# The last layer's slot-to-token table made on chip, its experts adding to x and scattering into the output

## The chip, the cores and the metric

The kernel runs on one core of one Trainium2 chip. A core has five engines with a queue each: PE (matrix products, with a row of its own, PEld, for loading weights), DVE (vector work), ACT (activations), POOL (general work, and the DMAs whose addresses come from a table in memory), and SP (the other DMAs here). They run on their own and meet at semaphores. The metric is the device time of one execution in microseconds, lower is better. Compared are medians of several runs; the profile is of one execution.

## The reference, cut to what matters

x has 4 x 1024 tokens of 256 numbers. Four parts add to it in turn: a latent attention, a mixture of 16 experts, a context attention, and a mixture of 8 experts. The change lies in the last one:

```python
def _L1_ffn_ref(x, Wg, W1, W2):                 # x is layer-normed ahead; T = 4096, E = 8, cap = 512
    logits = xt @ Wg
    probs = jax.nn.softmax(logits, axis=-1)
    pT = probs.T
    _, top_idx = jax.lax.top_k(pT, cap)
    sel = jnp.zeros((E, T), dtype=bool).at[jnp.arange(E)[:, None], top_idx].set(True)
    masked = jnp.where(sel, pT, -jnp.inf)
    assigned = sel.any(axis=0)
    tok2exp = jnp.where(assigned, jnp.argmax(masked, axis=0), jnp.argmax(pT, axis=0))
    weights = jnp.take_along_axis(probs, tok2exp[:, None], axis=1)[:, 0]
    out = jnp.zeros_like(xt)
    for e in range(E):
        gate = jnp.where(tok2exp == e, weights, 0.0)
        h = jax.nn.gelu(xt @ W1[e], approximate=False) @ W2[e]
        out = out + gate[:, None] * h
    return out.reshape(B, S, D)
...
x = x + _L1_ffn_ref(_layernorm(x, axis=-1), L1_ffn_Wg, L1_ffn_W1, L1_ffn_W2)
```

Each token goes to exactly one expert. Tokens are sorted by expert into tiles of 128 slots, each expert starting a new tile: at most 40 tiles (`T1`), so 5120 slots for 4096 tokens, and some slots stay empty.

## The kernel before, in words

x stays in SBUF all along (`x_sb`, 128 partitions by 32 tiles `TT` of 256 numbers; token t * 128 + p is on partition p). The kernel is a row of blocks. In a block each engine has its own program, and all engines meet at the block's end. The last layer is built from these:

- `normalise` (tag "d"): DVE takes means and variances of x, then for eight groups of four tiles writes the normalised rows into one of two buffers (L682), PE turns them, ACT and DVE split them into a high and a low half, and PE forms the logits of the router. SP stores each group's rows to HBM (L649), and DVE writes a buffer again only when its store has landed. Rows are gathered from there later.
- `route1`: softmax, a search of 30 steps for each expert's threshold (`search`, with the loading of the expert weights beside it), `take` for the ranks, and a last block in which DVE works out for each token the number of its slot (up to L2202): an expert's first tile times 128, plus the token's rank in the expert. PE forms three sums over all tokens in this block (L2207 to L2209).
- `sorted_experts`: POOL first makes the table that says which token sits in which slot. It writes zeros to a table in HBM (L2290), scatters the token numbers into it in 32 indirect DMAs of 128 words (L2293), waits for all, and reads the table back (L2296). Then it gathers the normalised rows of tile j into one of four buffers (L2301), waiting from the fifth tile on until PE has turned the tile four before. PE runs in a fixed order of steps: hidden layer of tile j+1, turning of the hidden values of j, turning of the rows of j+2, second layer of j-1. ACT does the Gelu and the high halves, DVE the low halves and the copy of the result (L2355), SP stores the result to a table of slots in HBM (L2311).
- `combine`: POOL gathers for each of the 32 token tiles the rows of the result table by slot (L1507), DVE multiplies by the router's weight and adds to x (L1544), and SP stores a megabyte of x to the output after each eight tiles (L1517).

The order of the work is the order written in each engine's program; waits are semaphore counts. A semaphore of a DMA rises by 16 when the whole transfer has landed.

Of the kernel before, what the change touches and what calls it, by code (L numbers as in the profile page):

```python
# [9 lines left out]
F32 = mybir.dt.float32  # L10
# [7 lines left out]
P = 128  # L18
# [589 lines left out]
def normalise(nc, x_sb, ident, xh, xl, rows, gate, E, logits, tag="", given=None):  # L608
# [5 lines left out]
    with ExitStack() as ctx:  # L614
# [14 lines left out]
        stored = [sem(f"ln_rows_stored{i}") for i in range(2)]  # L629
        gate_loaded, gate_hi, gate_lo = sem("gate_loaded"), sem("gate_hi"), sem("gate_lo")  # L630
# [9 lines left out]
        with nc.Block() as block:  # L640
            @block.sync
            def _(sp):
                if gate is not None:
                    sp.dma_start(g32[:, :, :], gate.rearrange("(k p) e -> p k e", p=P)).then_inc(gate_loaded, 16)
                if rows is not None:
# [4 lines left out]
                    for i in range(2):  # L650
                        sp.wait_ge(stored[i], 16 * (NG // 2))

# [255 lines left out]
def constants(nc, ctx):  # L908
# [6 lines left out]
           "keep_8": sb("keep_8", [P, 256]), "tile_no": sb("tile_no", [P, 64])}  # L915
    made = ctx.enter_context(nc.semaphore("constants_made"))
    with nc.Block() as block:
        @block.gpsimd
        def _(pool):
# [11 lines left out]
            pool.iota(cst["tile_no"][:, :], pattern=[[1, 64]], base=0, channel_multiplier=0, allow_small_or_imprecise_dtypes=True)  # L931
# [1171 lines left out]
def route1(nc, io, cst, logits, r, tile_expert, ws):  # L2103
# [3 lines left out]
    with ExitStack() as c1:  # L2107
# [33 lines left out]
        with ExitStack() as c2:  # L2141
# [12 lines left out]
            row = sb2("r1_slot_row", [P, TT], I32)  # L2154
            pq = [c2.enter_context(nc.psum_tensor(f"r1_p{i}", [P, 512], F32)) for i in range(3)]
            step_s, summed = (c2.enter_context(nc.semaphore(n)) for n in ("r1_slots_step", "r1_summed"))
            with nc.Block() as block:
                @block.vector
                def _(dve):
# [36 lines left out]
                    slot, scatter = r["slot"][:, 0, :], r["scatter"][:, 0, :]  # L2196
                    step.then(dve.tensor_copy(slot, m[:, :]))

                    step.then(dve.tensor_scalar(row[:, :], slot, P - 1, None, ALU.bitwise_and))
                    step.then(dve.tensor_scalar(row[:, :], row[:, :], T1, None, ALU.mult))  # L2200
                    step.then(dve.tensor_scalar(scatter, slot, P.bit_length() - 1, None, ALU.logical_shift_right))
                    step.then(dve.tensor_tensor(scatter, scatter, row[:, :], ALU.add))  # L2202

                @block.tensor
                def _(pe):
# [3 lines left out]
                    pe.matmul(pq[2][:, 0:W], cst["ones"][:, :], flat(one), start=True, stop=True).then_inc(summed, 1)  # L2209

# [37 lines left out]
def sorted_experts(nc, io, ident, cst, xn_rows, table, y_rows, r, tile_expert, ws, sw):  # L2248
# [3 lines left out]
    R = 4  # L2252
    with ExitStack() as ctx:
        sb = lambda n, s, d=F32: ctx.enter_context(nc.sbuf_tensor(n, s, d))
        sem = lambda n: ctx.enter_context(nc.semaphore(n))
        ids = sb("s_ids", [P, T1], I32)
        xr = sb("s_rows", [P, R, D])
# [5 lines left out]
        ys = sb("s_y", [P, R, D])  # L2263
        xb, yb, hb, tb = ([ctx.enter_context(nc.psum_tensor(f"s_{n}{i}", [P, 512], F32)) for i in range(2)] for n in ("x", "y", "h", "t"))
        zeroed, scattered, read = sw[0:3]
        gathered = sw[3:3 + R]
        stored = [sem(f"s_stored{i}") for i in range(R)]
# [4 lines left out]
        y_made, y_copied = sem("s_y_made"), sem("s_y_copied")  # L2272
# [14 lines left out]
        with nc.Block() as block:  # L2287
            @block.gpsimd
            def _(pool):
                pool.dma_start(table.rearrange("(p c) o -> p (c o)", p=P), cst["zero"][:, 0:T1]).then_inc(zeroed, 16)  # L2290
                pool.wait_ge(zeroed, 16)
                for t in range(TT):
                    pool.indirect_dma_start(out=table, out_offset=bass.IndirectOffsetOnAxis(ap=r["scatter"][:, 0, t:t + 1].bitcast(U32), axis=0),  # L2293
                                            in_=cst["token"][:, t:t + 1], in_offset=None).then_inc(scattered, 16)
                pool.wait_ge(scattered, 16 * TT)
                pool.dma_start(ids[:, :], table.rearrange("(p j) o -> p (j o)", p=P)).then_inc(read, 16)  # L2296
                pool.wait_ge(read, 16)
                for j in range(T1):
                    if j >= R:
                        pool.wait_ge(x_turned, j - R + 1)  # L2300
# [4 lines left out]
            def _(sp):  # L2305
# [7 lines left out]
                with sp.Fori(0, T1 // R) as i:  # L2313
                    for p in range(R):
                        put(i, p)
# [213 lines left out]
```

## Time and profile before

| What | us |
|---|---|
| median of 3 runs (lowest, highest) | 2952.42 (2946.83, 2954.3) |
| the profiled execution | 2956.2 |
| its span, first to last instruction | 2954.2 |
| PE, DVE, ACT, POOL busy in the span | 2275.3, 1919.4, 1191.5, 422.5 |
| last layer: from its layer norm (2515.1) to the end | 439.1 |
| of it, slot numbers ready to first gather of rows | 2683.9 to 2731.1 |
| of it, first gather to last copy of a result | 2731.1 to 2903.6 |
| of it, from there to the end | 2903.6 to 2954.2 |

Times of single instructions are given from the start of the span. Line numbers (L2301) are those of the kernel before. In a row of the timeline the words behind the arrow in square brackets say how long the engine was idle ahead of the instruction and what ended that. PE's clock has two levels, 1.2 and 2.4 GHz; the column PEclk gives the mean granted share of the higher one. Two tiles named alike but for a digit are shown under one name.

### The profile page before, as it was taken

How to read it: one execution, taken by the hardware profiler on the slowest of the kernel's cores; microseconds unless marked ns; L12 is line 12 of the kernel's file. 1: busy time of each engine (PE TensorE's matmuls, PEld its weight loads, DVE VectorE, ACT ScalarE, POOL GpSimd, SP SyncE). 2: the span in 40 equal slices, each digit the busy share in tenths (PEclk: the TensorE clock that was granted, in tenths of full speed). 3: DMA queues.
4: the chain of work that ended last, by engine and by line, in shares of the span. 5: the costliest groups of instructions: out<-in, count | busy, mean ns of one | idle time of the engine just before them, and what ended most of it. 6: DMA issues, size and time to landing. Idle time of an engine off the chain costs nothing. (4 is left out here: it accounts for less than half of the span.)

```text
span 2954.2 us, 39675 instructions
## 1 busy us (share of the span) xinstructions
PE 2275.3 (77%) x13078; PEld 1642.4 (56%) x13079; DVE 1919.4 (65%) x3491; ACT 1191.5 (40%) x2857; POOL 422.5 (14%) x425
## 2 busy tenths in 40 slices
PE   4899999999999995588597999961368878310892
PEld 3555555555555553477486999961244444210772
DVE  5788888787888876755533555546658887762333
ACT  2444444444444442311122555530267786310330
POOL 0000000000000000200262222216310000134224
PEclk8899999999999997788798999986579999655996
DMA  3476767676766674200003444424151220320224
GB/s 127 101 157 141 172 146 154 137 173 142 158 139 155 144 163 104 63 0 0 1 1 85 133 127 125 126 64 109 50 145 31 43 43 1 100 71 1 63 65 129
DMA packets 134855, 287.15 MB, mean 97 GB/s; under 512 B 29723, under 2 KB 70188, under 8 KB 134204
## 3 DMA queue, kind: packets, MB, share of 16 engines
q1 hardware_dynamic: 117095, 245.75, 34.4%
q0 software_dynamic: 15888, 38.99, 5.3%
q8 instruction: 77, 1.26, 0.2%
q10 hardware_dynamic: 1733, 0.64, 0.1%
q14 instruction: 62, 0.51, 0.1%
HBM read 88.97 MB, written 39.22 MB: 43 GB/s over the span
## 5 line engine op out<-in xcount | busy, mean ns | idle before, releaser
L503 ACT ACTIVATE probs<-tile,neg_max 128x1178 f32<-128x1178 f32 x256 | 318.6, 1245 | 486.7 <-DVE neg_max L551 486.7
L551 DVE TENSOR_REDUCE neg_max<-tile 128x1 f32<-128x1178 f32 x256 | 351.6, 1374 | 156.4 <-PE tile L365 156.1
L405 PE MATMUL out_acc<-probsT,v_pair 128*64 128x256 f32 (+1 forms) x2560 | 386.8, 402 | 26.0 <-DMA probsT<-probs_blocks 26.0
L560 DVE STREAM_TRANSPOSE probs_blocks<-probs 128x1152 f32<-128x1152 f32 x256 | 342.1, 1336 | 0.0
L364 PE MATMUL tile<-k_high_low,q_high_twice 128*128 128x512 f32 (+1 forms) x768 | 291.8, 380 | 9.0 <-ACT probs L503 6.7
L365 PE MATMUL tile<-k_high_low,q_low 128*128 128x512 f32 (+1 forms) x768 | 252.4, 359 | 0.0
L405 PEld LDWEIGHTS out_acc<-probsT,v_pair 128*64 128x64 f32 (+1 forms) x2560 | 142.9, 136 | 162.8 <-issue 86.6
L364 PEld LDWEIGHTS tile<-k_high_low,q_high_twice 128*128 128x128 f32 x768 | 145.8, 190 | 128.6 <-issue 100.2
L1874 ACT ACTIVATE c_exps<-c_s,c_neg_max 128x154 f32<-128x154 f32 x512 | 192.7, 407 | 19.7 <-DVE c_neg_max L1921 18.0
L921 POOL MEMSET ones<- 128x128 f32 x1 | 0.2, 204 | 1144.8 <-POOLq L311 1144.8
L365 PEld LDWEIGHTS tile<-k_high_low,q_low 128*128 128x128 f32 x768 | 147.3, 192 | 23.6 <-issue 0.2
L1040 PE MATMUL ex_h<-ex_x_hi,ex_w_hi 128*128 128x384 f32 (+1 forms) x512 | 159.4, 311 | 1.0 <-DVE ex_x_lo L1384 1.0
L1041 PE MATMUL ex_h<-ex_x_lo,ex_w_hi 128*128 128x384 f32 (+1 forms) x512 | 159.0, 311 | 0.0
L1042 PE MATMUL ex_h<-ex_x_hi,ex_w_lo 128*128 128x384 f32 (+1 forms) x512 | 159.0, 311 | 0.0
L1397 DVE TENSOR_TENSOR ex_gated<-ex_gated,ex_h 128x256 f32<-128x256 f32 (+1 forms) x128 | 62.4, 487 | 145.6 <-ACT ex_gated L1354 145.6
L1141 ACT ACTIVATE sh_gated<-sh_h 128x512 f32<-128x512 f32 x64 | 38.3, 598 | 283.8 <-PE sh_h L1042 283.8
L1040 PE MATMUL sh_h<-xT_hi,sh_w_hi 128*128 (+1 forms) x256 | 106.0, 414 | 46.6 <-PEq L959 29.3
L1998 PE MATMUL c_s<-keys_stack,q_stack 97*128 97x308 f32 (+1 forms) x256 | 75.0, 377 | 67.0 <-ACT c_exps L1874 48.0
L1354 ACT ACTIVATE ex_gated<-ex_h 128x256 f32<-128x256 f32 (+1 forms) x128 | 56.0, 438 | 166.9 <-PE ex_h L1042 166.9
L1921 DVE TENSOR_REDUCE c_neg_max<-c_s 128x4 f32<-128x616 f32 x128 | 100.9, 794 | 31.8 <-PE c_s L1998 31.8
L1874 ACT ACTIVATION_READ_ACCUMULATOR c_exps<-c_s,c_neg_max 128x1 f32 x512 | 115.1, 225 | 0.0
L1998 PEld LDWEIGHTS c_s<-keys_stack,q_stack 97*128 97x128 f32 x256 | 42.0, 203 | 127.5 <-ACT c_exps L1874 90.6
(411 smaller groups left out, 5526.7 us busy)
## 6 DMA issues: line engine op xcount, KB each, us to landing
probsT<-probs_blocks SPq DMA_DIRECT2D x768, 144.0 KB, 3.7
probsT<-probs_blocks SPq DMA_DIRECT2D x256, 160.0 KB, 3.0
ex_stage<-in_L_ffn_ew SPq DMA_DIRECT2D x48, 512.0 KB, 3.7
y_rows<-ex_y POOLq DMA_DIRECT2D x16, 640.0 KB, 3.2
q_stack<-q_hi SPq DMA_DIRECT2D x16, 512.0 KB, 8.3
w_stage<-in_L_ffn_W SPq DMA_DIRECT2D x16, 512.0 KB, 3.8
y_rows<-s_y SPq DMA_DIRECT2D x40, 128.0 KB, 1.7
x_sb<-in_x SPq DMA_DIRECT2D x4, 1024.0 KB, 12.4
```

What stands on the lines that cost most here:

```text
L364: pe.matmul(dst[:, a:a + n], qh[:, (t // 2) % 2, h, q], k1[:, par, h, a:a + n], start=True, stop=False)
L365: ins = pe.matmul(dst[:, a:a + n], ql[:, (t // 2) % 2, h, q], k1[:, par, h, a:a + n], start=False, stop=True)
L405: ins = pe.matmul(outp[h * DH:(h + 1) * DH, 0:256], v[0:rows(c), (t // 4) % 2, c, h * DH:(h + 1) * DH], pT[0:rows(c), t % 2, :, c, 2 * h:2 ...
L503: act.activation(probs[:, n % PROBS, 0:KEYS], tile[(5 * t + j) % 2][:, 0:KEYS], ACT.Exp, bias=neg_max[:, t % 2, j:j + 1], accum_out=sums[: ...
L551: dve.tensor_reduce(neg_max[:, t % 2, j:j + 1], tile[(5 * t + j) % 2][:, 0:KEYS], AX.X, ALU.max, negate=True).then_inc(maxed, 1)
L560: dve.transpose(pb[:, t % 2, :, 0:KC - 1, j, :].rearrange("p b c r -> p c b r"), probs[:, n % PROBS, 0:(KC - 1) * P].rearrange("p (c b r) ...
L1040: pe.matmul(out, w_hi, x_hi, start=first, stop=False)
L1041: pe.matmul(out, w_hi, x_lo, start=False, stop=False)
L1042: return pe.matmul(out, w_lo, x_hi, start=False, stop=last)
L1874: ins = act.activation(exps_sb[:, n, h, :], st[n % 2][:, h // 2, (h % 2) * S:(h % 2 + 1) * S], ACT.Exp, bias=neg[:, par, col], accum_out=s ...
L1921: dve.tensor_reduce(neg[:, par, n * 4:n * 4 + 4], st[n % 2][:, :, 0:2 * S].rearrange("p q (h s) -> p q h s", h=2), AX.X, ALU.max, negate=T ...
L1998: ins = pe.matmul(st[n % 2][:, q, 0:2 * S], qs[:, par, pair, n * P:(n + 1) * P], k, start=True, stop=True)
```

## The change

The slot-to-token table is made in `route1`, without HBM. Each token's slot number is cut into a low part (slot in the tile, 0 to 127) and a high part (tile, 0 to 39). DVE makes a one-hot row of each, multiplies the high one by the token's number plus one and by its weight, and PE sums the products of low and high one-hots over the 32 token tiles into one bank of PSUM. What comes out is, for each slot, the token plus one (0 for an empty slot) and its weight. DVE makes three tables of it: `ids` for the gather, `places` for the scatter (beyond the last row for an empty slot), and the slot's weight. The one-hots lie in x's own space in SBUF, since `normalise` now also stores x to HBM, in the second half of each normalised row. The gather fetches both halves, 2 KB a row, into eight buffers (also in x's space). DVE no longer copies the result: it multiplies it by the slot's weight and adds x, and POOL scatters the rows of the sum into the output, leaving out those beyond the last row. `combine` is no longer called for this layer.

```diff
@@ normalise
+                if beside is not None:
+                    o = beside.rearrange("(b t p) d -> b p t d", p=P, t=TB)
+                    for b in range(B):
+                        sp.dma_start(o[b], x_sb[:, b * TB:(b + 1) * TB, :]).then_inc(beside_stored, 16)
                 if rows is not None:
...
+                if beside is not None:
+                    sp.wait_ge(beside_stored, 16 * B)
@@ route1, last block, DVE
-                    slot, scatter = r["slot"][:, 0, :], r["scatter"][:, 0, :]
-                    step.then(dve.tensor_copy(slot, m[:, :]))
-                    step.then(dve.tensor_scalar(row[:, :], slot, P - 1, None, ALU.bitwise_and))
-                    step.then(dve.tensor_scalar(row[:, :], row[:, :], T1, None, ALU.mult))
-                    step.then(dve.tensor_scalar(scatter, slot, P.bit_length() - 1, None, ALU.logical_shift_right))
-                    step.then(dve.tensor_tensor(scatter, scatter, row[:, :], ALU.add))
+                    step.then(dve.tensor_copy(si[:, :], m[:, :]))
+                    step.done(dve.tensor_scalar(low[:, :], si[:, :], P - 1, None, ALU.bitwise_and))
+                    step.then(dve.tensor_scalar(high[:, :], si[:, :], P.bit_length() - 1, None, ALU.logical_shift_right))
...
+                    step.then(dve.tensor_tensor(high_hot, on_tiles(high_f[:, :]),
+                                                cst["tile_no"][:, 0:T1].rearrange("p (t a) -> p t a", t=1).broadcast_to([P, TT, T1]), ALU.is_equal))
+                    dve.tensor_tensor(carried[:, :, 0, :], high_hot, on_tiles(token_f[:, :]), ALU.mult)
+                    dve.tensor_tensor(carried[:, :, 1, :], high_hot, on_tiles(r["weight"][:, 0, :]), ALU.mult).then_inc(hot, 1)
+                    for c in range(HOT):
+                        ts = slice(c * (TT // HOT), (c + 1) * (TT // HOT))
...
+                        dve.tensor_tensor(low_hot[:, ts, :], low_f[:, ts].rearrange("p (t r) -> p t r", r=1).broadcast_to(shape),
+                                          cst["tile_no"][:, :].rearrange("p (t r) -> p t r", t=1).broadcast_to(shape), ALU.is_equal).then_inc(hot, 1)
+                    dve.wait_ge(inverted, 1)
...
+                    step.done(dve.tensor_scalar(empty[:, :], pq[3][:, 0:T1], 0.5, 2.0 * TOK, ALU.is_lt, ALU.mult))
+                    step.done(dve.tensor_scalar(ids[:, :], pq[3][:, 0:T1], -1.0, 0.0, ALU.add, ALU.max))
+                    step.then(dve.tensor_copy(slot_weight[:, :], pq[3][:, T1:2 * T1]))
+                    step.then(dve.scalar_tensor_tensor(out=places[:, :], in0=pq[3][:, 0:T1], scalar=-1.0, in1=empty[:, :], op0=ALU.add, op1=ALU.add))
@@ route1, last block, PE
+                    pe.wait_ge(hot, 1)
+                    for t in range(TT):
+                        if t % (TT // HOT) == 0:
+                            pe.wait_ge(hot, t // (TT // HOT) + 2)
+                        ins = pe.matmul(pq[3][:, 0:2 * T1], low_hot[:, t, :], carried[:, t].rearrange("p v a -> p (v a)"), start=t == 0, stop=t == TT - 1)
+                    ins.then_inc(inverted, 1)
@@ sorted_experts
-    R = 4
+    R, RO = 8, 4
...
+                for j in range(T1 + R):
                     if j >= R:
-                        pool.wait_ge(x_turned, j - R + 1)
-                    pool.indirect_dma_start(out=xr[:, j % R, :], out_offset=None, in_=xn_rows,
+                        pool.wait_ge(y_joined, j - R + 1)
+                    if j < T1:
+                        pool.indirect_dma_start(out=xr[:, j % R, :], out_offset=None, in_=both_rows,
+                                                in_offset=bass.IndirectOffsetOnAxis(ap=ids[:, j:j + 1].bitcast(U32), axis=0)).then_inc(gathered[j % R], 16)
+                    if j >= R:
+                        q = j - R
+                        pool.indirect_dma_start(out=rows, out_offset=bass.IndirectOffsetOnAxis(ap=places[:, q:q + 1].bitcast(U32), axis=0),
+                                                in_=ys[:, q % RO, :], in_offset=None, bounds_check=TOK - 1, oob_is_err=False).then_inc(stored[q % RO], 16)
...
-                        if not (isinstance(j, int) and j - 1 < R):
-                            dve.wait_ge(stored[q], (j - 1 - q) * (16 // R))
-                        dve.tensor_copy(ys[:, q, :], yb[q % 2][:, 0:D]).then_inc(y_copied, 1)
+                        if not (isinstance(j, int) and j - 1 < RO):
+                            dve.wait_ge(stored[o], (j - 1 - o) * (16 // RO))
+                        dve.scalar_tensor_tensor(out=ys[:, o, :], in0=yb[q % 2][:, 0:D], scalar=slot_weight[:, bass.ds(j - 1, 1)],
+                                                 in1=xr[:, q, D:2 * D], op0=ALU.mult, op1=ALU.add).then_inc(y_joined, 1)
@@ build
-            combine(nc, x_sb, y_rows, r["slot"], r["weight"], 1, "combine1", sw1, out=out)
+            sorted_experts(nc, io, ident, x_sb, both_rows, sorted_ids, tile_expert, ws, sw1, out)
```

What moves in the engines' queues is seen in three places. POOL first, from the end of the weights' loading to the end of the kernel. Before (`slot_token` is the table in HBM, `s_ids` its copy in SBUF, `s_rows` the buffers of the gathered rows):

```order
L2288 UNCONDITIONAL_BRANCH
L2290 DMA slot_token<-zero_ids 128x40
L2293 DMA slot_token<-token,r_slot_or_beyond 5120x1 x32
L2296 DMA s_ids<-slot_token 128x40
L2301 DMA s_rows<-xn_rows,s_ids 128x256 x40
L2287 UNCONDITIONAL_BRANCH
L1502 UNCONDITIONAL_BRANCH
L1507 DMA combine_rows<-y_rows,r_slot_or_zero 128x256 x32
```

And POOL at the same place of the changed kernel, whose own line numbers these are (`x_sb` now holds the gathered rows, `sorted_token` and `sorted_place` are the tables `ids` and `places`):

```order
L2324 UNCONDITIONAL_BRANCH
L2331 DMA x_sb<-xn_and_x_rows,sorted_token 128x512 x9
L2335 DMA out_x<-s_y,sorted_place 4096x256
L2331 DMA x_sb<-xn_and_x_rows,sorted_token 128x512
L2335 DMA out_x<-s_y,sorted_place 4096x256
...
L2331 DMA x_sb<-xn_and_x_rows,sorted_token 128x512
L2335 DMA out_x<-s_y,sorted_place 4096x256 x9
L2323 UNCONDITIONAL_BRANCH
```

The 34 transfers ahead of the first gather and the 32 gathers of the combine are gone; 40 scatters stand in turn with the gathers, each gather ahead of the scatter of the tile eight before.

DVE next, at the end of `route1`. Before, from the slot numbers to the experts' first instruction:

```order
L2195 TENSOR_REDUCE r_max<-r_rank 128x32
L2197 CAST r_slot_or_zero<-r_max 128x32
L2199 TENSOR_SCALAR r_slot_row<-r_slot_or_zero 128x32
L2200 TENSOR_SCALAR r_slot_row<-r_slot_row 128x32
L2201 TENSOR_SCALAR r_slot_or_beyond<-r_slot_or_zero 128x32
L2202 ISA r_slot_or_beyond<-r_slot_or_beyond,r_slot_row 128x64
L2157 UNCONDITIONAL_BRANCH
```

DVE there in the changed kernel, from the last of the small conversions on (`r_p` is the bank of PSUM that PE sums into; the one-hots are written to `x_sb`):

```order
L2216 TENSOR_SCALAR r_token_f<-r_token_f 128x32
L2219 TENSOR_TENSOR x_sb<-r_slot_high_f,tile_no 128x1280
L2221 TENSOR_TENSOR x_sb<-x_sb,r_token_f 128x32x40
L2222 TENSOR_TENSOR x_sb<-x_sb,r_slot_weight 128x32x40
L2226 TENSOR_TENSOR x_sb<-r_slot_low_f,tile_no 128x1024 x4
L2230 TENSOR_SCALAR r_empty<-r_p 128x40
L2231 TENSOR_SCALAR sorted_token<-r_p 128x40
L2232 COPY sorted_weight<-r_p 128x40
L2233 SCALAR_TENSOR_TENSOR sorted_place<-r_p,r_empty 128x40
L2171 UNCONDITIONAL_BRANCH
```

Five small operations have become seven, and behind them stand seven large ones and, past a wait for PE, four small ones.

SP last, in the layer norm. Before:

```order
L1829 UNCONDITIONAL_BRANCH
L641 UNCONDITIONAL_BRANCH
L644 DMA dgate<-in_L_ffn_Wg 128x2x8
L649 DMA xn_rows<-dln_rows 128x4x256 x8
L640 UNCONDITIONAL_BRANCH
```

And SP there in the changed kernel (`xn_and_x_rows` is the table whose rows hold both halves):

```order
L1836 UNCONDITIONAL_BRANCH
L642 UNCONDITIONAL_BRANCH
L645 DMA dgate<-in_L_ffn_Wg 128x2x8
L649 DMA xn_and_x_rows<-x_sb 128x8x256 x4
L654 DMA xn_and_x_rows<-dln_rows 128x4x256 x8
L641 UNCONDITIONAL_BRANCH
```

Four stores of x stand ahead of the eight row stores, with no wait of their own.

## Rows read from the trace of the kernel before

**Rows 1.** Stages: start:end, length, PE, PEld, DVE, ACT, POOL busy, PEclk, DMA.

```profile
2682.20:2731.05 48.85, 0.00 (x0) 0.00 (x0) 1.50 (x6) 0.00 (x0) 32.24 (x35) 0.50 0.02 1
2731.05:2903.60 172.55, 154.02 (x960) 131.63 (x960) 56.84 (x120) 56.26 (x121) 38.26 (x40) 0.96 0.20 60
2903.60:2954.20 50.60, 0.00 (x0) 0.00 (x0) 15.28 (x32) 0.00 (x0) 30.98 (x32) 0.54 0.54 169
```

**Rows 2.** The chain that ended last, its share of the span by line.

```profile
by line: POOL combine_rows L1507 0.6%; DMA combine_rows<-y_rows,r_slot_or_zero 0.5%; issue 0.2%; DVE x_sb L1544 0.1%; POOLq L1501 0.0%; PEldq L1501 0.0%
```

**Rows 3.** Timeline, slot numbers to first gather: start, length, engine, line.

```profile
2682.83 0.18 DVE L2197 CAST r_slot_or_zero<-r_max 128x32 int32<-128x32 f32 x1
...
2683.69 0.19 DVE L2202 CUSTOM_DVE_ANT_0 r_slot_or_beyond<-r_slot_or_beyond,r_slot_row 128x64 uint16<-128x64 uint16 x1
2684.83 0.60 POOL L2290 DMA_DIRECT2D slot_token<-zero_ids  x1 [61.61 <-POOLq L2157]
...
2688.23 0.98 POOL L2293 DMA_INDIRECT slot_token<-token,r_slot_or_beyond  x1 [0.30 <-issue]
...
2731.05 0.99 POOL L2301 DMA_INDIRECT s_rows<-xn_rows,s_ids  x1 [1.62 <-DMA s_ids<-slot_token]
```

**Rows 4.** Timeline of PE in the experts, two turnings seven tiles apart.

```profile
2751.79 0.38 PE L2391 MATMUL s_x<-ident,s_rows 128*128 128x128 f32 x2
...
2780.19 0.38 PE L2391 MATMUL s_x<-ident,s_rows 128*128 128x128 f32 x2
```

**Rows 5.** Timeline of the end: last copy, first gather, last add.

```profile
2903.14 0.42 DVE L2355 COPY s_y<-s_y 128x256 f32<-128x256 f32 x1 [1.39 <-PE s_y L2406]
...
2906.59 0.96 POOL L1507 DMA_INDIRECT combine_rows<-y_rows,r_slot_or_zero  x1 [27.47 <-PEq L1501]
...
2948.84 0.48 DVE L1544 SCALAR_TENSOR_TENSOR x_sb<-combine_rows,r_slot_weight,x_sb 128x256 f32<-128x256 f32 x1 [0.79 <-DMA combine_rows<-y_rows,r_slot_or_zero]
```

**Rows 6.** Groups by line: busy us, mean ns; last row: ns min/median/max.

```profile
L2183 DVE TENSOR_TENSOR r_past<-tile_no,r_tiles_upto 128x320 f32<-128x320 f32 x1 | 0.5, 493 | 0.0
L2345 DVE TENSOR_TENSOR s_g_lo<-s_t,s_g_hi 128x512 fp32r<-128x512 f32 x40 | 27.7, 692 | 105.3 <-ACT s_g_hi L2331 105.3
L1544 DVE SCALAR_TENSOR_TENSOR x_sb<-combine_rows,r_slot_weight,x_sb 128x256 f32<-128x256 f32 x32 | 15.3, 485 | 30.5 <-DMA combine_rows<-y_rows,r_slot_or_zero 30.5
L2301 POOL DMA_INDIRECT s_rows<-xn_rows,s_ids x40 | 38.3, 957 | 111.4 <-PE s_x L2391 108.6 <-DMA s_ids<-slot_token 1.6 <-issue 1.2
...
L1122 POOL DMA_INDIRECT slot_token<-token,slot_or_beyond x64: 966/970/1414, 1449.7 to 1536.2; - x64
```

**Rows 7.** Timeline of PE: FP32 products in `route1`, transposes in the layer norm.

```profile
2673.66 0.60 PE L2207 MATMUL r_p<-r_count,ones 128*128 128x8 f32 x2 [7.41 <-DVE r_count L2170]
2674.11 1.20 PE L2208 MATMUL r_p<-r_one_hot,before 128*128 128x256 f32 x2
2675.10 1.06 PE L2209 MATMUL r_p<-r_one_hot,ones 128*128 128x256 f32 x2
...
2531.29 3.67 PE L756 MATMUL dln_T<-ident,dln_rows 128*128 128x128 f32 x16 [17.17 <-DVE dln_rows L682]
...
2537.05 1.10 PE L756 MATMUL dln_T<-ident,dln_rows 128*128 128x128 f32 x8
```

**Rows 8.** DMA issues: queue, count, KB each, median us from issue to landing.

```profile
y_rows<-s_y SPq DMA_DIRECT2D x40, 128.0 KB, 1.7
x_sb<-in_x SPq DMA_DIRECT2D x4, 1024.0 KB, 12.4
...
out_x<-x_sb SPq DMA_DIRECT2D x4, 1024.0 KB, 4.9
```

**Rows 9.** Timeline of the layer norm: SP's issues and DVE's third group.

```profile
2515.13 0.40 SPq L644 DMA_DIRECT2D dgate<-in_L_ffn_Wg  x1
2531.26 19.03 SPq L649 DMA_DIRECT2D xn_rows<-dln_rows  x8
...
2535.62 1.38 DVE L682 TENSOR_SCALAR dln_rows<-x_sb,dln_mean_var,dln_inv 128x256 f32<-128x256 f32 x4
```

More of the change, by code:

```diff
@@ L605, with normalise @@
 NT0 = CAP0 // P
-def normalise(nc, x_sb, ident, xh, xl, rows, gate, E, logits, tag="", given=None):
+def normalise(nc, x_sb, ident, xh, xl, rows, gate, E, logits, tag="", given=None, beside=None):
     GT = 4
@@ L2100, with route1 @@
 SLOTS1 = T1 * P
-def route1(nc, io, cst, logits, r, tile_expert, ws):
+def route1(nc, io, cst, logits, r, tile_expert, ws, x_sb, sorted_ids):
     with ExitStack() as c1:
@@ new lines, in _ @@
+                    step.then(dve.tensor_copy(low_f[:, :], low[:, :]))
+                    step.done(dve.tensor_scalar(token_f[:, :], token_f[:, :], 1.0, None, ALU.add))
+                    on_tiles = lambda t: t.rearrange("p (t a) -> p t a", a=1).broadcast_to([P, TT, T1])
+                    step.then(dve.tensor_tensor(high_hot, on_tiles(high_f[:, :]),
+                                                cst["tile_no"][:, 0:T1].rearrange("p (t a) -> p t a", t=1).broadcast_to([P, TT, T1]), ALU.is_equal))
@@ L2262, in sorted_experts @@
         gl = sb("s_g_lo", [P, 2, H1], F32R)
-        ys = sb("s_y", [P, R, D])
+        ys = sb("s_y", [P, RO, D])
         xb, yb, hb, tb = ([ctx.enter_context(nc.psum_tensor(f"s_{n}{i}", [P, 512], F32)) for i in range(2)] for n in ("x", "y", "h", "t"))
-        zeroed, scattered, read = sw[0:3]
-        gathered = sw[3:3 + R]
-        stored = [sem(f"s_stored{i}") for i in range(R)]
+        gathered = sw[0:R]
+        stored = sw[R:R + RO]
         x_turned, x_hi, x_lo = sem("s_x_turned"), sem("s_x_hi_done"), sem("s_x_lo_done")
@@ L2289, in _ @@
             def _(pool):
[L2290 to L2295, printed above, removed]
@@ L2296, in _ @@
-                pool.dma_start(ids[:, :], table.rearrange("(p j) o -> p (j o)", p=P)).then_inc(read, 16)
-                pool.wait_ge(read, 16)
-                for j in range(T1):
-                    if j >= R:
-                        pool.wait_ge(x_turned, j - R + 1)
-                    pool.indirect_dma_start(out=xr[:, j % R, :], out_offset=None, in_=xn_rows,
-                                            in_offset=bass.IndirectOffsetOnAxis(ap=ids[:, j:j + 1].bitcast(U32), axis=0)).then_inc(gathered[j % R], 16)
@@ L2304, in _ @@
-            @block.sync
-            def _(sp):
-                y_t = y_rows.rearrange("(j p) d -> p j d", p=P)
-                def put(i, p):
-                    j = i * R + p
-                    sp.wait_ge(y_copied, j + 1)
-                    sp.dma_start(y_t[:, bass.ds(j, 1), :], ys[:, p:p + 1, :]).then_inc(stored[p], 16)
-                with sp.Fori(0, T1 // R) as i:
-                    for p in range(R):
-                        put(i, p)
-                for p in range(R):
-                    sp.wait_ge(stored[p], 16 * (T1 // R))
+                rows = out.rearrange("b n d -> (b n) d")
@@ L2319, in _ @@
+                for i in range(RO):
+                    pool.wait_ge(stored[i], 16 * (T1 // RO))
             @block.scalar
```

54 lines of the change are left out of this document (32 added, 22 removed).

## The prediction

> **What bounds the kernel now.** I read the stages first, then the chain of waits, then the queues. The stage view cuts the last layer at three points [rows 1]: 48.9 us in which PE is idle and only POOL works, 172.6 us in which PE is busy for 154.0, and 50.6 us in which PE is idle again. The chain of work that ended last lies wholly in the third stretch and is POOL issuing gathers [rows 2]. So the end is set by POOL, then PE, then POOL, one after the other, with nothing of one beside another.
>
> The timeline of the first stretch [rows 3] shows why. DVE finishes the slot numbers at 2683.88 (2683.69 + 0.19), POOL starts at 2684.83, and issues 32 scatters, each some 0.97 us long with 0.30 us of idle time ahead, before the first gather of the experts at 2731.05. In the second stretch two turnings of rows that are seven tiles apart start at 2751.79 and 2780.19 [rows 4]: 28.40 / 7 = 4.06 us a tile, with PE busy for most of it. In the third [rows 5] the last expert result is copied at 2903.14, POOL starts gathering again at 2906.59, the last add is at 2948.84, and the store of the output ends the span at 2954.2.
>
> **The first stretch after the change.** From 2682.83, where the conversion of the slot numbers starts [rows 3], the first gather is 48.2 us away. In its place:
> - seven small DVE operations on 32 elements. Five such fill 2682.83 to 2683.88, 0.21 us each: 7 x 0.21 = 1.5 us.
> - three products of 1280 elements. 320 elements take 0.493 us and 512 take 0.692 [rows 6], so 0.199 / 192 = 1.04 ns an element: 0.493 + 960 x 1.04 = 1.49 us each, 4.5 us.
> - the first of four low one-hots, 1024 elements: 0.493 + 704 x 1.04 = 1.23 us. PE starts behind it. The other three lie beside PE.
> - 32 FP32 products of 80 columns. One FP32 product stands as two instructions [rows 7], so 64 are due. Two of 8 columns start 0.45 us before the next product (2673.66 to 2674.11), two of 256 columns 0.99 us before it: 0.225 and 0.495 us each, at the granted clock of 0.50 of this stretch [rows 1], which is 1.2 GHz. On the line between them 80 columns cost 0.225 + 72 x 0.00109 = 0.30; if the loading of the weights hides the product, 0.225. I take 0.25. Sixteen transposes of the layer norm run in 3.67 us at the low level, and the next eight take 1.10 us, at 2.4 GHz [rows 7]. So I take 4 us at the low level (16 instructions) and 48 at half of 0.25: 4 + 6.0 = 10.0 us. The ends are 64 x 0.118 = 7.6 us (transposes at the high level: 1.10 less one of 0.27, over 7) and 64 x 0.30 = 19.2 (all at the low level, nothing hidden).
> - four DVE operations on 40 elements: 4 x 0.21 = 0.85 us, then 0.95 us until POOL runs its first instruction, as at 2683.88 to 2684.83.
>
> Sum 1.5 + 4.5 + 1.2 + 10.0 + 0.85 + 0.95 = 19.0 us for 48.2: 29.2 us saved, between 20 and 31.6.
>
> The Trainium skill has a rule against this step. TensorE: Matmul & The Clock Gate, Part 3, says that a weight load overlaps products in flight only when they use other row groups, and the section on LDWEIGHTS prices one at columns / 1.2 GHz: 107 ns for 128 columns. All products here use all rows. By that rule 64 loads, an estimate of 6.8 us from that page, stand bare, and the sum below would be some 69.6 us instead of 76.4. The trace neither confirms nor excludes it: a product of 8 columns costs 0.225 us with its load and 248 more columns add only 0.27 [rows 7], so that load and product hide each other in part at most.
>
> **The third stretch after the change.** The last copy becomes an add that reads PSUM and x (0.485 us as the add of the combine, 0.42 before [rows 5, 6]), ending at 2903.6. POOL has nothing else left, since the scatter of the tile before was released one add earlier, and issues the last scatter 0.15 us later. Its rows must land: a plain store of the same 128 KB lands 1.7 us after its issue [rows 8]; an issue on POOL is 0.96 us long. I take 2.7 us, between 1.7 and 4. End at 2906.5 instead of 2954.2: 47.7 us saved.
>
> **The experts.** Per tile POOL now issues a gather and a scatter, 2 x (0.957 + 0.30) = 2.5 us [rows 3, 6], under the 4.06 us of PE that cover it. If the cover went, each us above 4.06 would cost 40 us in all. The gather of tile j waits for the add of tile j-8. Behind it in POOL's queue stands that tile's scatter, and five tile periods, 18 us or more, lie between this wait and the turning that needs the rows. DVE's add waits for the scatter four tiles back, 16 us earlier; behind that wait stands the low half of the next tile, for which PE waits. Both covers are several times an issue and a landing. A scatter that drops rows out of bounds is already in the trace and is no longer than one that doesn't (970 ns in the middle [rows 6], 0.98 us [rows 3]). The add is 0.06 us longer and stands last in DVE's turn: nothing. The stores on SP go. The first gather moves 256 KB for 128: 1024 KB land in 4.9 us and 128 KB in 1.7 [rows 8], so 128 KB more cost 3.2 x 128 / 896 = 0.46 us, once. The later ones are hidden. For the start of the experts' products I count no gain from a warmer PE clock: PE idles some 5 us ahead of it, as it idles through the whole first stretch now.
>
> **The layer norm.** Four stores of x, 1 MB each, go to SP ahead of the eight row stores. They start at 2515.5, behind the gate's load; the first row store follows at 2531.26, and its landing is needed at 2535.62, where DVE writes its buffer again [rows 9]. Four loads of this size land 12.4 us after issue in the middle, though queued with the weights [rows 8]. At that pace all are down by about 2532, and the row store lands with 1 us to spare. Cost 0. If the four went one by one, at 4.9 us each, they would end at 2535.1 and the row store near 2538: 2.4 us.
>
> **Sum.** 29.2 + 47.7 - 0.5 - 0.0 = 76.4 us. The profiled span 2954.2 becomes 2877.8, and with the 2.0 us that lie around the span in that run (2956.2) 2879.8. The median of the runs is 2952.4, 3.8 below the profiled run: 2952.4 - 76.4 = 2876.0.
>
> **Rivals.**
> - *The weight loads stay bare and the clock low*: 19.2 us for the products instead of 10, 2885. For it: the granted clock of 0.50 in the stretch [rows 1]. Against: the transposes of rows 7, whose next row stands at the high level. The rule of the skill quoted above speaks for this rival.
> - *The x stores push the row stores*: +2.4 us, 2878.4. For it: one queue. Against: the loads of the same size at the start.
> - *PE stays at the high level into the experts*: the first two hidden products at half their time save about 3 us: 2873. For it: only some 5 us idle. Against: the middle stretch of today has a mean granted clock of 0.96 [rows 1], that is (1 - 0.96) x 172.6 / 0.5 = 14 us at the low level, behind an idle PE.
> - *Slower: the scatters land late and DVE's add waits for them.* The place is the wait on the scatter four tiles back. It decides from a landing of some 14 us after issue, and to eat the whole 76 us each tile must last 4.06 + 76.4 / 40 = 5.97 us, so a landing of about 22 us. At 6.2 us a tile the time would be 2876 + 40 x 2.14 = 2962. For it: 128 rows to scattered places in HBM, and two transfers a tile on POOL's queue. Against: every landing in the rows is under 13 us even with megabytes queued, and the longest issue of a scatter that drops rows is 1.41 us [rows 6].
>
> **How the numbers follow.** Forecast with its small errors 0.60 (2868 to 2884), bare loads 0.18, x stores 0.10, warm start 0.08, slower 0.02, and 0.02 for a gain that almost vanishes in a slower experts' loop without turning round (2952). The range 2866 to 2891 takes the first four: the products' upper end gives 2885.2, its lower end with a warm start 2870.6, and single runs lie 5.6 below and 1.9 above their median. About 0.3% (9 us) is what a measurement of this kernel can tell from no change. Faster 0.96, same 0.02, slower 0.02.
>
> **What would show it.** Right: one gap without PE work of 5 us, not 48, ahead of the first turned rows; 64 products in 8 to 19 us; tiles still 4.06 us apart; the span ending 3 us behind the last add, with no combine. Wrong: POOL's gathers waiting longer than the tile, DVE waiting on a scatter, the second group of the layer norm starting behind 2535.6, or PE idle before its rows land for a reason not in this list.

## The result and the profile after

| | before | changed |
|---|---|---|
| median, us | 2952.82 | 2886.77 |
| lowest to highest | 2946.83 to 2954.3 | 2885.03 to 2887.37 |
| ratio, 95% interval | | 0.9779, 0.9762 to 0.9796 |
| profiled span | 2954.2 | 2885.7 |

The changed kernel is 66 us faster. The forecast was 76.4 us and 2876.0; the measured time lies in the range, near its upper end.

The stage view of the changed kernel, cut where [rows 1] is cut (slot numbers to first gather, first gather to last add, from there to the end), with the same columns:

```profile
2680.20:2703.23 23.03, 13.91 (x64) 13.73 (x64) 11.01 (x19) 0.00 (x0) 0.00 (x1) 0.50 0.00 1
2703.23:2875.68 172.45, 153.25 (x960) 131.23 (x960) 59.04 (x120) 56.14 (x121) 78.09 (x79) 0.96 0.28 86
2875.68:2885.70 10.02, 0.00 (x0) 0.00 (x0) 0.00 (x1) 0.00 (x0) 0.98 (x1) 0.60 0.01 0
```

The first stretch went from 48.9 to 23.0 us and the third from 50.6 to 10.0; the second is as long as before, with twice the work on POOL in it (78.1 us against 38.3). What is odd is the third: one POOL instruction of 0.98 us in 10 us.

The timeline of the first stretch (answers [rows 3]), DVE, PE and POOL:

```profile
2680.83 0.18 DVE L2210 CAST r_slot_index<-r_max 128x32 int32<-128x32 f32 x1
...
2681.82 1.49 DVE L2219 TENSOR_TENSOR x_sb<-r_slot_high_f,tile_no 128x1280 f32<-128x1280 f32 x1
...
2686.16 4.62 DVE L2226 TENSOR_TENSOR x_sb<-r_slot_low_f,tile_no 128x1024 f32<-128x1024 f32 x4
2687.52 13.91 PE L2245 MATMUL r_p<-x_sb 128*128 128x80 f32 x64 [13.36 <-DVE x_sb L2226]
2701.47 0.20 DVE L2230 TENSOR_SCALAR r_empty<-r_p 128x40 f32<-128x40 f32 x1 [10.69 <-PE r_p L2245]
...
2703.23 1.00 POOL L2331 DMA_INDIRECT x_sb<-xn_and_x_rows,sorted_token  x1 [82.02 <-SPq L2323]
2706.55 0.69 PE L2414 MATMUL s_x<-ident,x_sb 128*128 128x128 f32 x2 [5.12 <-DMA x_sb<-xn_and_x_rows,sorted_token]
```

From the conversion of the slot numbers to the first gather are 22.4 us, 13.9 of them PE's 64 instructions, at the low clock from the first to the last (PEclk 0.50 in the stage's row). DVE waits 10.7 us for them.

The end (answers [rows 5]): the last add and the last scatter, and then the queue instructions at the end of the block (duration in ns as min/median/max, first and last start in us):

```profile
2875.20 0.48 DVE L2377 SCALAR_TENSOR_TENSOR s_y<-s_y,sorted_weight,x_sb 128x256 f32<-128x256 f32 x1 [1.32 <-PE s_y L2429]
2876.48 0.98 POOL L2335 DMA_INDIRECT out_x<-s_y,sorted_place  x1 [0.83 <-DVE s_y L2377]
```

```profile
L2323 POOLq COMPARE_BRANCH  x1: 33/33/33, 2878.7 to 2878.7; - x1
L2323 POOLq DRAIN  x1: 6585/6585/6585, 2878.8 to 2878.8; - x1
L2323 POOLq EVENT_SEMAPHORE  x2: 17/17/17, 2885.5 to 2885.5; - x2
```

POOL's wait for the scatters is over at 2878.7, 3.0 us behind the last add. Then POOL's queue drains for 6.59 us, and only then does POOL report to the others that the block is over. All other engines had drained by 2875.8. The page's chain of waits ends at the scatter and doesn't show this, since a drain is not counted as work.

### The profile page after: what moved, and what is told of

Same layout as the page of the kernel before. It is cut to its first block and busy times, and to the rows that moved or that the text cites. A ratio compares the mean times of both kernels' runs of the same rounds, so it can differ in the third digit from the quotient of the medians.

```text
span 2885.7 us, 39492 instructions
## 1 busy us (share of the span) xinstructions
PE 2283.3 (79%) x13142; PEld 1653.5 (57%) x13143; DVE 1914.4 (66%) x3472; ACT 1191.4 (41%) x2857; POOL 402.1 (14%) x399
## 5 line engine op out<-in xcount | busy, mean ns | idle before, releaser
L1148 ACT ACTIVATE sh_gated<-sh_h 128x512 f32<-128x512 f32 x64 | 38.3, 598 | 283.6 <-PE sh_h L1049 283.6
## 6 DMA issues: line engine op xcount, KB each, us to landing
x_sb<-in_x SPq DMA_DIRECT2D x4, 1024.0 KB, 12.4
```

## The experiments

Differences of 2 to 4 us are about the size of an interval here (0.0015 of the time, 4.4 us), so for these the stretches of the traces decide, and the medians are only given beside them.

**The drain at the end.** One word in the last block, and the same in the kernel before:

```diff
@@ sorted_experts
-        with nc.Block() as block:
+        with nc.Block(no_gpsimd_drain=True) as block:
```

> The changed kernel, with one difference: POOL's queue doesn't drain at the end of the last block (the block ends in a barrier of semaphores alone; all its scatters are still waited for). Theory: in the changed kernel the rows of the last scatter have landed at 2878.6, and POOL's drain of 6.59 us (2878.8 to 2885.4) is then all that the end waits for. Without it the span ends at about 2879.1, and the time falls by 6.6 us to about 2880.2. Rival: the drain only shows a wait that is there anyway (the scatters' descriptors are still being worked off, and the program can't end before that): no change, 2886.8. A third way: the drain is short work put off, and half of it comes back in the end of the program: 2883 to 2884.

Measured: 2880.92, ratio 0.9753 (0.9740 to 0.9767). From the first gather to the end of the span: 2877.9 - 2702.01 = 175.9 us, against 182.5 with the drain. The 6.6 us are gone, and nothing came back.

> The kernel before, with the same difference at the end of its last block (the combine). Theory: there the drain ended at 2950.2, 3.6 us ahead of the landing of the last megabyte of the output, which SP waits for, so it was hidden: no change, 2952.8 within 2. Rival: what a drain costs is paid wherever it stands: 5 to 7 us less, 2946 to 2948.

Measured: 2953.27, ratio 0.9996 (0.9987 to 1.0006): no change. The trace of before had the row all along, in queue rows of the combine's last stretch:

```profile
L1501 POOLq DRAIN  x1: 11057/11057/11057, 2939.1 to 2939.1; - x1
L1501 SPq COMPARE_BRANCH  x1: 38/38/38, 2953.8 to 2953.8; - x1
```

There the drain ended at 2939.1 + 11.06 = 2950.2, and SP waited for the last megabyte until 2953.8. The experts' block of before also had one (7.30 us from 2877.9, so until 2885.2); the last result was copied 18 us later. The change took the cover away. (A drain's start is when the queue reaches it; instructions before it may still be running.)

Is the drain work of its own, or the end of something that runs on beside POOL? A memset on POOL of space that nobody reads, between the last wait and the drain:

```diff
@@ sorted_experts, POOL
                 for i in range(RO):
                     pool.wait_ge(stored[i], 16 * (T1 // RO))
+                pool.memset(x_sb[:, 16:32, :], 0.0)
```

> The changed kernel with 3.6 to 3.8 us of work more on POOL (a memset of space that nobody reads) between the landing of the last scatter and POOL's drain. Theory: the drain is work of its own that begins when it is asked for: it takes 6.59 us again and the time grows by the memset, to 2890.5. Rival: it is the end of something that runs on beside POOL after the last transfer: the drain shrinks by as much as it starts later, to about 2.9 us, and the time stays 2886.8.

Measured: 2892.23, ratio 0.9789 (0.9774 to 0.9804).

```profile
2881.88 3.51 POOL L2339 MEMSET x_sb<- 128x4096 f32 x1 [1.26 <-DMA out_x<-s_y,sorted_place]
```

```profile
L2323 POOLq DRAIN  x1: 10123/10123/10123, 2881.9 to 2881.9; - x1
```

10.12 us less the memset's 3.51 is 6.61: the drain began behind the memset and was as long as ever. From the start of the last scatter to the end of the span it is 12.6 us instead of 9.2. So it is work of its own, paid when asked for.

**The products: columns, loads or clock?** Half the columns first:

```diff
@@ route1, DVE
-                    step.then(dve.tensor_copy(slot_weight[:, :], pq[3][:, T1:2 * T1]))
+                    step.then(dve.tensor_copy(slot_weight[:, :], pq[3][:, 0:T1]))
...
@@ route1, PE
-                        ins = pe.matmul(pq[3][:, 0:2 * T1], low_hot[:, t, :], carried[:, t].rearrange("p v a -> p (v a)"), ...)
+                        ins = pe.matmul(pq[3][:, 0:T1], low_hot[:, t, :], carried[:, t, 0, :], ...)
```

> The changed kernel with products of 40 columns instead of 80: the slots' weights are left out (the token's number stands in their place), so the output is another one. Theory: at 80 columns an instruction costs what the loading of 128 x 128 FP32 weights costs, and the columns are hidden: 64 times 0.217 again, 13.9 us, time 2886.8 within 1. Rival: the columns set it: 64 times 0.11, 7 us less, 2880; on the line that the prediction drew (0.225 at 8 columns, 0.30 at 80) 40 columns would be some 0.04 less each, 2.2 us less in all, 2884.5.

Measured: 2888.03, ratio 0.9775 (0.9760 to 0.9790). The timeline of PE:

```profile
2689.41 13.85 PE L2245 MATMUL r_p<-x_sb 128*128 128x40 f32 x64 [13.35 <-DVE x_sb L2226]
```

13.85 against 13.91 us, both at 1.2 GHz: of 80 columns the second 40 cost next to nothing. Then the clock: products that nobody reads, on PE while it waits for the one-hots, 16 in one run and 27 in the other.

```diff
@@ route1, PE
+                    for _ in range(16):
+                        pe.matmul(pq[4][:, 0:W], cst["ones"][:, :], flat(one), start=True, stop=True)
                     pe.wait_ge(hot, 1)
```

> The changed kernel, with 16 products more (of 256 columns, FP32, into a bank of PSUM that nobody reads) in the 13.4 us in which PE waits for the one-hots. Theory of the clock: the 64 products for the table took 13.9 us, 0.217 each, because the granted clock was 0.50 through all of them. After the added products it is at the high level, and the 64 take 0.118 to 0.13 each, 7.6 to 8.3 us: 5.6 to 6.3 us less; the experts' first products, which stood 10.8 us at the low level, may start at the high level too, for another 2 to 4 us. 2877 to 2881. Rival: what sets the 0.217 is not the clock but the loading of weights, and PE stays at the low level through it whatever came before: the 64 take 13.9 us again, 2886.8. Slower, 2888 to 2890, if the added products run behind 2687.5.

Measured: 2885.21, ratio 0.9768 (0.9754 to 0.9781), with the table's products at 13.91 us again.

> The changed kernel with 27 added products (256 columns, FP32) instead of the 16 of the run before, so that PE works until the table's products start. In that run the 16 took 8.32 us, so their later part ran at 0.23 each, the high level, then PE stood idle for 5.3 us, and the 64 products took 13.9 us again. Theory: the clock fell in those 5.3 us, and without the gap the 64 take 0.118 each, 7.6 us: the time falls by 6.3 us to 2880.5. Rival: products of 80 columns don't hold the high level, whatever stands ahead of them: the first few of the 64 at 0.118, the others at 0.217, 12 to 13.9 us in all, 2885 to 2887.

Measured: 2878.17, ratio 0.9748 (0.9732 to 0.9765). The stretches of both runs, first with 16 and then with 27 added products (columns as in [rows 1]):

```profile
2680.00:2683.90 3.90, 3.90 (x19) 3.09 (x17) 3.61 (x13) 0.00 (x0) 0.00 (x0) 1.00 0.00 0
...
2686.00:2688.00 2.00, 0.00 (x0) 0.00 (x0) 2.00 (x3) 0.00 (x0) 0.00 (x0) 1.00 0.00 0
2688.00:2689.00 1.00, 0.00 (x0) 0.00 (x0) 1.00 (x2) 0.00 (x0) 0.00 (x0) 0.67 0.00 0
2689.00:2703.00 14.00, 13.84 (x64) 13.73 (x64) 3.42 (x4) 0.00 (x0) 0.00 (x0) 0.50 0.00 1
```

```profile
2685.30 7.34 PE L2247 MATMUL r_p<-x_sb 128*128 128x80 f32 x64 [0.29 <-DVE x_sb L2226]
```

```profile
2685.00:2692.70 7.70, 7.35 (x65) 7.22 (x64) 3.58 (x5) 0.00 (x0) 0.00 (x0) 1.00 0.00 0
```

With 16 the clock was at the high level when they ended at 2683.9, PE stood idle for 5.3 us, the clock fell in the last of them, and the table's products ran at 1.2 GHz through and through. With 27 there were only 0.29 us of idle time, and the same 64 took 7.34 us, 0.115 each. From the first one-hot to the first gather: 14.8 instead of 21.4 us. So the 0.217 was the price at 1.2 GHz, and the lower bound of the prediction (7.6) is close to the price at 2.4.

Does the price hang on the number of loads? Products in the rounded format of the experts, with the weight in two halves, one instruction each instead of two:

```diff
@@ route1
+            spare = nc.alloc_sbuf_tensor_at("r1_one_hots", [P, TT * D], F32R, offset=start)
...
-                    dve.tensor_tensor(carried[:, :, 1, :], high_hot, on_tiles(r["weight"][:, 0, :]), ALU.mult).then_inc(hot, 1)
...
+                    dve.tensor_tensor(carried[:, :, 1, :], high_hot.bitcast(F32), on_tiles(weight_hi[:, :].bitcast(F32)), ALU.mult)
+                    dve.tensor_tensor(high_hot, high_hot.bitcast(F32), on_tiles(weight_lo[:, :].bitcast(F32)), ALU.mult).then_inc(hot, 1)
...
-                        ins = pe.matmul(pq[3][:, 0:2 * T1], ...)
+                        ins = pe.matmul(pq[3][:, 0:3 * T1], ...)
```

> The changed kernel with the table's products in the rounded format that the experts use: token, high half and low half of the weight in 120 columns, one instruction for a product instead of two, 32 in all. Theory: an instruction costs the loading of its weights, and a load in this format is shorter, so that DVE sets the end: 1.49 + 3 x 1.41 + 4.6 us of one-hots and the last eight products behind them, some 11.5 to 12 us from the first one-hot to the table instead of 19.6: 7.5 to 8 us less, 2879. If a load costs 0.217 in either format, PE ends 7 + 32 x 0.217 = 14 us after the start: 5.6 us less, 2881. Rival: no gain, because 120 columns at the low level and a wait for DVE eat it: 2885 to 2887.

Measured: 2879.27, ratio 0.9751 (0.9735 to 0.9767).

```profile
2687.18 7.05 PE L2250 MATMUL r_p<-r_one_hots 128*128 128x120 f32 x32 [14.76 <-DVE r_one_hots L2230]
```

32 instructions at 0.220 us: at 1.2 GHz the price of one is the same within 2% in either format, and with 40, 80 or 120 columns; half the instructions are half the time. So the theory of a shorter load in the rounded format fails. The first gather came 5.4 us sooner, as the expectation said for a load of 0.217 in either format.

The one-hots in eight parts (high and low one-hots and both products of four token tiles together), so that PE starts earlier:

```diff
@@ route1, DVE
-            HOT = 4
+            HOT = 8
...
+                    for c in range(HOT):
+                        step.done(dve.tensor_tensor(high_hot[:, ts, :], on_tiles(high_f), ..., ALU.is_equal))
```

> The changed kernel with the one-hots made in eight parts of four token tiles each (all three products and the low one-hot of a part together) instead of all high ones first. Theory: PE is what the table waits for, 13.9 us whenever it starts, so a start 3.9 us earlier (after 1.7 us of DVE's work instead of 5.6) is gained in full unless DVE falls behind (a part costs DVE some 1.7 us and PE 8 x 0.217 = 1.74): 2882.5 to 2884.5. Rival: smaller parts cost DVE so much more in waits that PE waits for each of them: no change, 2886.8, or 1 slower.

Measured: 2883.53, ratio 0.9767 (0.9751 to 0.9783). PE starts 1.45 us behind the first one-hot instead of 5.70, the 64 take 13.95 us, and the first gather comes 4.2 us sooner: gained in full.

**The start of the experts.** Five added products in the 4 us before the rows land:

```diff
@@ sorted_experts, PE
+                for _ in range(5):
+                    pe.matmul(yb[1][:, 0:2 * P], ident[:, :], x_sb[:, 31, :], start=True, stop=True)
                 all_steps(pe, step)
```

> The changed kernel with five added products (256 columns, FP32, into a bank of PSUM not in use yet) at the start of the experts' program on PE, in the 4 us before the first rows land. Theory: behind them the experts start at the high level; today they run 10.8 us at the low one, in which PE works some 8.7 us, half of which would go, less what ACT and DVE then take in its place: 2 to 4 us less, 2883 to 2885. Rival: the waits between the first steps let the clock fall again, or the added products end late: no change or up to 1 us slower, 2886.8 to 2888.

Measured: 2883.37, ratio 0.9768 (0.9752 to 0.9784). From the first turning of rows to the third: 6.8 us (2705.34 to 2712.13) instead of 9.9 (2706.55 to 2716.49), so 3.1 us.

**Together.** Two runs. First the drain left out at the end of three blocks; then that with parts and added products (17 and 7):

> The changed kernel without POOL's drain at the end of three blocks: the last one, the routed experts of the first layer (there POOL drains 7.99 us from 1971.5, and every other engine has arrived by 1967.6) and the combine of the first layer (POOL drains until 2083.8, DVE has arrived at 2081.9). Theory: a drain of POOL is paid in full wherever POOL has issued DMAs and arrives last at the end of a block: 6.6 + 8.0 + 1.9 = 16.5 us less, 2870.3 within 2. Rival: in the middle of the program a drain only takes the place of other work that POOL's first transfers of the next block then wait for: 6.6 us less and little more, 2878 to 2881.

Measured: 2880.58, ratio 0.9751 (0.9736 to 0.9765). The rival holds for the routed experts: the next block, in which semaphores are cleared, drains in its place.

```profile
L2452 POOLq DRAIN  x1: 7895/7895/7895, 1975.4 to 1975.4; - x1
```

From the last store of the routed experts to the first gather of the combine: 13.3 us, 13.5 before. The combine's moved on, too: the layer norm behind it, in which POOL's drain was 0.05 us, drains for 5.26 us from 2085.2. But DVE and others work there until 2114, so this one is covered, and the layer norm starts 0.85 us behind the combine's last add instead of 2.67. A drain that is left out is owed to the next one, and costs something only where that one has no cover.

> All that gained, together: no drain in three blocks, the one-hots in eight parts, 17 added products of 256 columns ahead of the table's products and 7 ahead of the experts. Theory: the parts add up where they don't meet: 16.5 us for the drains; from the first one-hot to the table 11.4 instead of 19.6 us, because with products of 0.114 DVE sets the pace (8 parts of 1.31 us and the last 8 products), so 8.2; the experts' start 3.4. 2886.8 - 28.1 = 2858.7, between 2855 and 2864. Rival: in parts, PE waits for DVE between them, the clock falls to the low level within the table's products, and they take 13.9 us from their start as in the run with parts alone; and if the clock is low, the 7 products ahead of the experts end late: 2886.8 - 16.5 - 3.2 = 2867, or 1 to 2 more.

Measured: 2872.76, ratio 0.9725 (0.9711 to 0.9738). The 8 drained us were still there, and the rival's clock came too:

```profile
2682.80:2684.10 1.30, 1.12 (x8) 0.97 (x8) 1.30 (x6) 0.00 (x0) 0.00 (x0) 1.00 0.06 13
2684.10:2685.00 0.90, 0.83 (x5) 0.83 (x5) 0.90 (x4) 0.00 (x0) 0.00 (x0) 0.65 0.00 0
...
2686.00:2694.00 8.00, 8.00 (x40) 8.00 (x40) 4.66 (x15) 0.00 (x0) 0.00 (x0) 0.50 0.00 0
```

The table's products began at the high level behind 0.95 us without work, and ran in groups of eight with 0.19 us between the first three; the clock fell between 2.6 and 3.5 us after their start. After the fall no gap was left, and the clock didn't rise again by the end of the 64, 9.5 us later. The seven added products ran mostly at the low level, too (6.07 us), and so the first turning came 5.3 us behind the first gather instead of 3.3.

So the last run took the plain one-hots, 27 added products without a gap, and no drain in the clearing block either:

```diff
@@ routed_experts, combine, sorted_experts, clear_semaphores
-        with nc.Block() as block:
+        with nc.Block(no_gpsimd_drain=True) as block:
...
@@ route1, PE
+                    for _ in range(27):
...
@@ sorted_experts, PE
+                for _ in range(7):
...
```

> The changed kernel with four things from the runs so far: no drain of POOL at the end of the last block, of the routed experts, of the combine of the first layer, and of the block of 0.8 us between those two in which semaphores are cleared (in the run without three drains the 7.99 us went from the first to this one, 7.90 us, so nothing was gained there); 27 added products ahead of the table's products, in one piece as in the run that kept the high level; 7 added products ahead of the experts. Theory: 6.6 for the last drain, 8 for the routed experts' once no drain follows it, 1.7 for the combine's (1981.3 to 2083.9 became 1984.2 to 2085.1), 6.6 for the table's products, 3.4 for the experts' start: 2886.8 - 26.3 = 2860.5, between 2857 and 2865. Rival: POOL's first transfers of the combine wait for what the drain did, so the 8 are paid there: 2868.5.

Measured: 2863.09, ratio 0.9694 (0.9681 to 0.9707), faster than both kernels. The timeline at the two places:

```profile
1966.11 0.53 POOL L1317 DMA_DIRECT2D y_rows<-ex_y  x1 [18.72 <-ACT ex_y L1348]
1971.49 1.00 POOL L1514 DMA_INDIRECT combine_rows<-y_rows,slot_or_zero  x1 [4.85 <-POOLq L2456]
```

```profile
2678.89 7.34 PE L2247 MATMUL r_p<-x_sb 128*128 128x80 f32 x64 [0.57 <-DVE x_sb L2226]
2687.44 3.26 PE L2445 MATMUL s_y<-x_sb,ident 128*128 128x256 f32 x14 [1.21 <-PEq L2171]
2691.39 0.44 PE L2416 MATMUL s_x<-ident,x_sb 128*128 128x128 f32 x2 [0.69 <-DMA x_sb<-xn_and_x_rows,sorted_token]
```

5.4 us between store and gather instead of 13.5, the table at the high level, and the experts start on it: 23.7 us less than the changed kernel, where the parts had summed to 26.3, within the range given. The drain has not vanished. It stands in the layer norm behind the combine, in the changed kernel and in this run:

```profile
L641 POOLq DRAIN  x1: 53/53/53, 2084.0 to 2084.0; - x1
```

```profile
L641 POOLq DRAIN  x1: 6098/6098/6098, 2072.3 to 2072.3; - x1
```

It ends at 2078.4, and DVE works on this layer norm beyond 2100: the drain is covered.

## Why the prediction was right, and where it missed

| term, us | predicted | measured |
|---|---|---|
| seven small operations | 1.5 | 0.99 |
| three products of 1280 elements | 4.5 | 4.34 |
| first low one-hot, until PE starts | 1.23 | 1.36 |
| 64 products | 10.0 (7.6 to 19.2) | 13.91 |
| four operations and POOL's start | 1.80 | 1.80 |
| slot numbers to first gather | 19.0 for 48.2 | 22.4 for 48.2 |
| first gather to first turning, longer by | 0.46 | 0.47 |
| experts, first turning to last result | no change | 0.6 less |
| layer norm | 0 | 0 |
| last result to the end | 3.4 for 51.1 | 10.5 for 51.1 |
| sum | -76.4 | -66.5 |

(Results count from the start of the last copy or add: 2903.14 to 2954.2, 2875.20 to 2885.7. The two medians differ by 66.05, the two profiled spans by 68.5. Of these, 2.3 us lie ahead of the last layer norm, where nothing was changed: its first transfer starts at 2515.13 and 2512.85.)

*The end* is the step that failed, by 7.1 us. "POOL has nothing else left ... Its rows must land ... End at 2906.5" was right up to the landing: the rows were down 2.9 to 3.0 us behind the end of the add, where it had 2.9 (POOL started 0.80 us behind the add, not 0.15, and the rows landed 2.2 us behind that instead of the 2.7 taken). But the block ends when POOL's queue has drained, and that is 6.59 us more. The prediction asked for what is late next once the combine is gone, and looked only at transfers and engines; the queue's rows of the same blocks had the answer. The Trainium skill (VectorE: DVE Perf Modes, The DRAIN you can't avoid) describes constant DRAINs of some 12 ns on all five engines as boilerplate of a kernel's preamble and postamble. Here, at the ends of blocks, POOL's drains are 34 to 53 ns where POOL had issued no DMA and its last instruction was over, and 5.45 to 7.99 us where the drain began behind the landing of DMAs that POOL had issued; the measurement decides.

That the time lies in the range all the same is luck as far as the end goes: the upper part of the range was drawn for the products, and no term and no rival stood for the drain. The two misses, 7.1 us at the end and 3.4 in the first stretch, went the same way and together fitted under it.

*The products* are a term that was mis-sized, by 3.9 us within its bounds. The error was the clock: taking the transposes of [rows 7] as the model, it let the clock rise after 16 instructions. It never rose. The price of one, "if the loading of the weights hides the product, 0.225", was the right end of the line: 0.217.

*The rival of bare loads* gave 2885, nearest to the 2886.8, but it isn't what happened: its 19.2 us were 13.9, and its time comes near because of the drain. Half of it holds, the clock. By the rule of the Trainium skill quoted in the prediction (TensorE: Matmul & The Clock Gate, Part 3) loads would stand bare, so 40 columns less would show. They didn't (13.85 against 13.91 us), and PEld is busy for 13.73 of the 13.91 us, beside PE; the measurement decides. (The ends of products are modelled in the profile, so the second figure alone proves little.) No run here tells a load that hides its product from a least time for an instruction. The Trainium skill (TensorE: Matmul & The Clock Gate, LDWEIGHTS) prices a load of 128 columns at 107 ns. The 0.115 us of an instruction at 2.4 GHz is near that; at 1.2 GHz the runs show 0.217.

*The experts* held: turnings seven tiles apart start at 2724.58 and 2752.81, 4.03 us a tile against 4.06 [rows 4]. The waits of DVE in this stretch (for, total, times, longest) show none for a scatter, so the rival of a slower kernel has nothing to stand on:

```profile
DVE s_g_lo L2366 <- ACT s_g_hi L2352: 102.2, 40, 4.7
DVE s_x_lo L2369 <- ACT s_x_hi L2357: 9.7, 2, 5.6
DVE s_y L2377 <- PE s_y L2429: 1.3, 1, 1.3
```

The landings are short, too (median):

```profile
x_sb<-xn_and_x_rows,sorted_token POOLq DMA_INDIRECT x40, 3.4
out_x<-s_y,sorted_place POOLq DMA_INDIRECT x40, 2.6
```

*PE at the high level into the experts* didn't happen, as the prediction held; the added products show that it would be worth 3.1 us, where that rival had 3.

*The layer norm* cost nothing. The rows that answer to [rows 9], and the landing of the stores of x:

```profile
2512.85 0.41 SPq L645 DMA_DIRECT2D dgate<-in_L_ffn_Wg  x1
...
2533.34 1.38 DVE L689 TENSOR_SCALAR dln_rows<-x_sb,dln_mean_var,dln_inv 128x256 f32<-128x256 f32 x4
```

```profile
xn_and_x_rows<-x_sb SPq DMA_DIRECT2D x4, 1024.0 KB, 8.5
```

The four land 8.5 us after issue in the middle, where the prediction took 12.4, and 11.6 at most; the last is issued at 2515.9, so all are down by 2527.5, ahead of the first row store's issue at 2528.99. DVE's third group starts 20.49 us behind the gate's load in both kernels (2533.34 - 2512.85 and 2535.62 - 2515.13).

## What to carry to other kernels

When an edit takes away the last stretch of a block, ask what each engine's queue still has to do there: a drain that stood under another engine's transfer becomes the end. Look for the queue's rows at the block's last line, since the chain of waits doesn't show them. Leaving a drain out moves it to the next block that drains, so look there for other engines' work that covers it. And price products with fresh weights by the instruction and by the clock that the stretch really has: an idle time of 5.3 us ahead of them cost 6.6 us here (13.91 against 7.34), nearly as much as the products themselves at the high level.

## What the runs showed of the hardware

- POOL's drain behind its own DMAs is work of its own: 6.59 us, 6.61 when started later, 7.99 us at another place. If a block leaves it out, it is owed to the next block that drains: 7.90 us in the clearing of semaphores, 5.26 us in the layer norm behind the combine, and 6.10 us there when three blocks in a row left it out. It went for good only at the end of the program. What POOL does in it stays open.
- 64 products of 80 columns back to back, PE busy for 13.88 of 13.90 us, didn't raise the clock from 1.2 GHz; begun at 2.4 GHz, 0.29 us behind other products, they held it for 7.34 us. With short gaps between groups the clock fell among them. What tells these apart isn't settled by these runs.
